# Token-number scatters issued a stage later, and bias products padded from 2 to 128 rows

**Trace summary.** How to read it: one execution, slowest core, us unless ns; L and a number is a source line. 1 busy time by engine, 2 the same in 40 slices (tenths; PEclk the granted TensorE clock), 3 DMA queues, 4 the chain that set the end, 5 groups by cost and what they waited for, 6 DMA issues and landing times. The chain is left out here.

```text
span 2288.9 us, 35082 instructions
## 1 busy us (share of the span) xinstructions
PE 1997.1 (87%) x12074; PEld 1792.9 (78%) x12074; DVE 1258.0 (55%) x2856; ACT 977.1 (43%) x1866; POOL 390.6 (17%) x459
## 2 busy tenths in 40 slices
PE   4764999179996999999999999639699999988998
PEld 3653899157776988989989899538599999978998
DVE  5663555488844555465564555424466666644433
ACT  5762666134434434343343333122466666642111
POOL 0245332322100001010010100110212211102510
PEclk9876999589998999999999999769799999999999
DMA  6762665656424323231431312241677767739651
GB/s 191 184 120 67 191 186 155 164 161 188 153 96 152 110 84 56 69 71 35 85 59 66 75 31 48 54 153 33 213 241 246 235 226 240 246 129 263 189 156 37
DMA packets 150033, 312.29 MB, mean 136 GB/s; under 512 B 39456, under 2 KB 48192, under 8 KB 149898
## 3 DMA queue, kind: packets, MB, share of 16 engines
q1 hardware_dynamic: 103506, 218.51, 31.8%
q0 software_dynamic: 35040, 59.24, 10.4%
q10 hardware_dynamic: 11352, 32.76, 5.0%
HBM read 210.63 MB, written 99.62 MB: 136 GB/s over the span
## 5 line engine op out<-in xcount | busy, mean ns | idle before, releaser
L1810 ACT ACTIVATE q_ex<-q_qp,q_minus 128x376 f32<-128x376 f32 x128 | 73.4, 573 | 334.0 <-PE q_qp L80 334.0
L78 PE MATMUL ex_gu<-ex_x_hi,ex_w_hi 128*128 128x256 f32 x744 | 211.2, 284 | 3.8 <-issue 3.8
L1883 DVE SCALAR_TENSOR_TENSOR q_sq<-q_qp,q_more,q_ex 128x376 f32<-128x376 f32 x128 | 77.8, 608 | 246.8 <-ACT q_ex L1813 246.6
L80 PE MATMUL ex_gu<-ex_x_hi,ex_w_lo 128*128 128x256 f32 x744 | 211.3, 284 | 0.0
L79 PE MATMUL ex_gu<-ex_x_lo,ex_w_hi 128*128 128x256 f32 x744 | 210.6, 283 | 0.0
L78 PE MATMUL q_qp<-q_x_hi,q_wq_hi 128*128 128x376 f32 x512 | 171.7, 335 | 16.6 <-DMA q_kv_lo<-kv_lo 16.1
L79 PE MATMUL q_qp<-q_x_lo,q_wq_hi 128*128 128x376 f32 x512 | 171.7, 335 | 0.0
L80 PE MATMUL q_qp<-q_x_hi,q_wq_lo 128*128 128x376 f32 x512 | 171.6, 335 | 0.0
L78 PE MATMUL q_wp<-q_wo_hi,q_a_hi 128*125 128x512 f32 x384 | 164.1, 427 | 0.0
L79 PE MATMUL q_wp<-q_wo_lo,q_a_hi 128*125 128x512 f32 x384 | 153.5, 400 | 0.0
L80 PE MATMUL q_wp<-q_wo_hi,q_a_lo 128*125 128x512 f32 x384 | 152.6, 397 | 0.0
(11 more groups left out here) (419 smaller groups left out, 5909.2 us busy)
## 6 DMA issues: line engine op xcount, KB each, us to landing
ex_w_raw<-ffn_w SPq DMA_DIRECT2D x31, 1408.0 KB
ex_w_raw<-ffn_w SPq DMA_DIRECT2D x31, 512.0 KB
y<-ex_y ACTq DMA_DIRECT2D x31, 512.0 KB
tok_y<-te_y SPq DMA_DIRECT2D x27, 512.0 KB
tr_raw<-tok_w ACTq DMA_DIRECT2D x18, 448.0 KB, 7.0
xT_hi<-kv_x_hi SPq DMA_DIRECT2D x8, 752.0 KB
xT_lo<-kv_x_lo SPq DMA_DIRECT2D x8, 752.0 KB
q_x_hi<-xT_hi SPq DMA_DIRECT2D x8, 752.0 KB
```

The source lines that it names most:

```text
L78: eng.matmul(out, w_hi, x_hi, start=first, stop=False)
L80: return eng.matmul(out, w_lo, x_hi, start=False, stop=last)
L1810: a.activation(ex[:, z, :], qp[:, z, 0:BN], ACT.Relu, bias=minus[:, h:h + 1], scale=-1.0).then_inc(neg_done, 1)
L1883: v.scalar_tensor_tensor(out=sq[:], in0=qp[:, z, 0:BN], scalar=more[:, h:h + 1], in1=ex[:, z, :], op0=ALU.add, op1=ALU.max).then_inc(sq_do ...
```

**Timings so far.**

| what | value |
|---|---|
| time, median of 3 runs | 2293.91 us (2293.49 to 2297.16) |
| profiled execution: its own time, its span | 2290.6 us, 2288.9 us |
| busy: TensorE, VectorE, ScalarE, GpSimd | 1997.1, 1258.0, 977.1, 390.6 us |
| granted TensorE clock, mean | 0.931 |
| bias products: how many, median of one | 48, 490 ns |
| products of 128 rows beside them, median of one | 394 to 396 ns |
| zero and one fills at the join stage's start, GpSimd, 8 and 128 elements a partition | 0.11, 0.19 us |
| one scatter of token numbers on GpSimd, median | 1182 ns |

**Reference program.**

```python
h = _L0_tok_ref(x, ...)                       # (8, 375, 512)
h = h + _L0_attn_ref(_layernorm(h), ...)
h = h + _L0_ffn_ref(_layernorm(h), ...)

# in the attention
k = hidden_states @ Wk.T + bk                 # 512 columns each
v = hidden_states @ Wv.T + bv
sk = elu_plus_one(k)
kv = jnp.einsum('bhsd,bhse->bhde', sk, v)
...
# in the second mixture of experts (8 experts, the best 2 per token)
weights, indices = jax.lax.top_k(probs, K)
out = jnp.einsum('teh,ehd,te->td', h, w_down, combine)
sh = jax.nn.silu(xf @ shw_gate) * (xf @ shw_up) @ shw_down
out = out + sgate * sh
```

**Patch.** Two edits. The bias rows and their ones get 128 partitions instead of 2; the 126 further rows of `rows2` are zero, filled by GpSimd ahead of the stage's gathers, and the product reads all 128. The loop of scatters in the attention stage stops before the last sequence; that sequence's six scatters are issued by GpSimd at the beginning of the shared stage that follows.

```diff
 # join_phase
-        rows2 = sb("rows2", [2, 2, D], F32R)
-        ones2 = sb("ones2", [2, P], F32R)
+        rows2 = sb("rows2", [P, 2, D], F32R)
+        ones2 = sb("ones2", [P, P], F32R)
...
             nc.gpsimd.memset(ones2[:].bitcast(F32), 1.0).then_inc(pads, 1)
+            nc.gpsimd.memset(rows2[:].bitcast(F32), 0.0).then_inc(pads, 1)
...
-            pe.wait_ge(pads, 10)
+            pe.wait_ge(pads, 11)
...
-            v.scalar_tensor_tensor(out=rows2[:], in0=bias_hi[:].bitcast(F32), scalar=pick[:, 1:2], in1=bias[:],
+            v.scalar_tensor_tensor(out=rows2[0:2], in0=bias_hi[:].bitcast(F32), scalar=pick[:, 1:2], in1=bias[:],
                                    op0=ALU.mult, op1=ALU.add).then_inc(rows_done, 1)
 # attend_phase, GpSimd
-            for s in range(B):
+            for s in range(B - 1):
                 pool.wait_ge(slots_done, s + 1)
 # shared_phase, GpSimd
+            if late is not None:
+                ids_d, ids_out = late
+                for r in range(2):
+                    for t in range(NT - BT, NT):
+                        pool.indirect_dma_start(ids_d, bass.IndirectOffsetOnAxis(ap=routes["slots"][:, r, t:t + 1], axis=0),
+                                                routes["tids"][:, t:t + 1], None).then_inc(ids_out, 16)
 # build
-        shared_phase(nc, fT_hi, fT_lo, ffn_sh1, ffn_sh2, h2, EARLY, routes, "fa")
+        shared_phase(nc, fT_hi, fT_lo, ffn_sh1, ffn_sh2, h2, EARLY, routes, "fa",
+                     late=(ids, ids_out))
```

More of the change, by code:

```diff
@@ L1305, in _ @@
             a.preload_act_table_set("natural_log_exp_and_others")
-            act.wait_ge(pads, 10)
+            act.wait_ge(pads, 11)
             root(0)
@@ L1425, in _ @@
             variance(0)
-            dve.wait_ge(pads, 10)
+            dve.wait_ge(pads, 11)
             dve.wait_ge(bias_in, 32)
@@ L2031, in _, with shared_phase @@
             v.tensor_copy(routes["count"][:], rank[:, 0:E])
-def shared_phase(nc, fT_hi_d, fT_lo_d, w1, w2, h_d, seqs, routes, tag, y_d=None, dst=None):
+def shared_phase(nc, fT_hi_d, fT_lo_d, w1, w2, h_d, seqs, routes, tag, y_d=None, dst=None, late=None):
     KT = D // P
```

**Estimate beforehand.** TensorE was taken to bound the join stage (busy 210.23 of 220 us), GpSimd's scatters the attention stage's end. Savings of 15 (join), 8.6 (scatter issue) and 6 (gap) sum to 30 us: 2264 us, range 2256 to 2277.

**Outcome.** Run time went down by 1.0%.

The changed kernel takes 2271.63 us (median of 4 runs, 2269.64 to 2274.48) against 2294.57 us (2293.49 to 2297.16) before: ratio 0.9899, 95% interval 0.9882 to 0.9916. That is 22.9 us less; the profiled spans are 2288.9 and 2268.0 us, 20.9 us apart.

A forecast was written before the change was run, and what follows sets the result against it.

The forecast's parts named there:

- The bias product's 0.38 us: Join stage: each two-row bias product costs about 0.38 us beyond its place, from switching between 2 and 128 rows; 48 products.
- 16 of 18 us: Join stage: padding removes 48 x 0.38 = 18 us; VectorE, busy 167.54 us, must follow, so 16 were counted.
- The fill of the added rows with zeros, 0.8 us: Join stage start: GpSimd's zero fill ahead of the gathers adds about 0.8 us, estimated from 8- and 128-element fills.
- The 8.6 us: Attention stage's end: issuing the last sequence's six scatters, 1498.31 to 1506.92, leaves the path once moved.
- The gap behind them, counted at 6 us: Attention stage's end: GpSimd stands 11.63 us behind the scatters against 4.16 elsewhere; of 7.5 us difference, 6 should go.
- The yardstick, the 4.16 us at the end of the first stage: First stage's end: GpSimd's standing time where the stage waits for its own scatters, compared with 11.63 us after attention.
- run beside its loads and its products: Shared stage: the moved scatters run alongside its loads and products, so 8.6 us leave the path; no cost was counted.
- its case for a time that is not lower: Whole kernel: bias gap stays, fill adds 0.8 us, scatters delay shared loads equally; 2295 us; chances within 0.2% 0.02, slower 0.01.
- 14.6: Attention stage's end: forecast saving from 8.6 us of scatter issue plus 6 us of the gap behind it.
- 15: Join stage: forecast net saving in us, 16 from the padded bias products with the 0.8 us zero fill set against it.

**Why the prediction came out in its range, with three of its terms off.**

The change saved 22.9 us where 30 were forecast, a time of 2271.63 us against 2264 us and within the range of 2256 to 2277 us. The main cause of the gain is the end of the attention stage: the shared stage's first load comes 1.2 us after VectorE's last instruction there instead of 20.6 us, 19.4 us saved. The rest comes from the bias products, 9.4 us in the two profiles. Beside the shared stage's loads the moved scatters cost 7.8 us of it again. Put in alone, the moved scatters gave a ratio of 0.9943 (0.9923 to 0.9962) and the padding 0.9949 (0.9932 to 0.9967).

- **The bias product's 0.38 us come from its two rows: right.** Padded to 128 rows, the same products start 0.23 us apart through the bias product, and the 1.08 us become 0.70 us. The Trainium skill, TensorEngine Tiling (Array Packing), section Key Properties, says that changing the tiling mode drains TensorE. No run here shows whether a two-row product is such a change of mode; the trace shows that the 0.38 us vanish when 2 rows become 128.
- **The join stage was to gain 16 of 18 us, as VectorE "must follow": too high in the two profiles (9.4 us).** Summed over the stage VectorE had room (167.54 of 220 us). But a sequence that also adds up tokens for later ones keeps it busy 22.6 to 23.0 of its 25.2 to 25.8 us, with ScalarE's answers between. Those sequences went from 25.9 to 26.2 us to 25.2 to 25.8 us; the last two, without those additions, gained 2.0 to 2.2 us each. Some of TensorE's saved time became waits for the low halves of x, the products' input that VectorE makes (6.8 us in all before, 11.4 us after). Behind two such waits of 1.83 and 1.50 us the next products ran at a granted clock of 0.50, the lower of the clock's two levels (1.2 GHz): the bias product took 0.79 us, where it took 0.50 us behind waits of 0.82 us, and the two sequences that began so had a granted clock of 0.94 in the mean. With 3.3 us of VectorE's work taken out of each sequence, the distance from one sequence to the next fell to 23.7 us with 128 rows and was 25.9 us with two, so there the padding was worth 2.1 us per sequence. How far the term was off depends on the profile that is set against it: kernels with the same two-row join stage differ by 5.2 us in it, and the padding put in by itself gave 7.6 to 15.6 us.
- **The fill of the added rows with zeros, 0.8 us: its length nearly right, its place on the path not seen.** It took 0.96 us on GpSimd, and the first gather came 0.7 us later behind the stage's start than before; but the first bias product came 47.4 us behind it, where it was 47.6 us.
- **The 8.6 us in which the six scatters are issued leave the path: right. The gap behind them, counted at 6 us: too low.** It was worth 10.6 us. The drain, the instruction with which GpSimd closes its part of the stage, lasted 10.6 us past the last scatter's issue, because scatters were open; with none open the end takes 1.05 us. The yardstick, the 4.16 us at the end of the first stage, was wrong: that stage waited only 2.1 us for its scatters (issue ended at 209.06, the branch behind the wait came at 211.2). With a wait for the scatters added at the end of the attention stage, they needed 10.8 us there, and the kernel's time was the same as before (ratio 1.0007).
- **The moved scatters "run beside its loads and its products" in the shared stage, at no cost: wrong, and the largest miss.** The scatters held the DMA engines up: the loads moved at 90 and 49 GB/s in stretches where they had moved 354 and 268, ScalarE waited 18.1 us for weights instead of 3.9 once products had begun, and the stage's products took 75.3 us instead of 68.5. With the six scatters held until the first sequence was through, the loads ran at 356 GB/s, the products took 68.5 us again and the kernel 2261.37 us. The prediction had this only as its case for a time that is not lower, where the loads would lose as much as the scatters leave; they cost 7.8 us and the end of the stage gave 19.4.
- The Trainium skill, DMA: Bandwidth & Descriptors, section Issuing engines are not separate DMA queues, says that transfers of SyncE, ScalarE and GpSimd run on the same 16 DMA engines and interleave. The trace agrees: a queue of its own did not keep the scatters apart from SyncE's loads, whose rate fell to 90 GB/s at a DMA share of 1.01.

That the time lies in the range is in part luck. The end of the attention stage gave 4.8 us more than forecast (19.4 against 14.6); the join stage gave 5.6 us less (9.4 against 15) and the shared stage cost 7.8 us for which the sum had nothing. Without the 4.8 us the time would have been some 2276 us, at the edge of the range. Open remains why so few bytes hold the loads up so long; no run tried another size or another spread of the writes.

**What to carry to other kernels.**

A stage that ends right behind scatters pays for their completion, not only for their issue: read the drain of the engine that issued them (the instruction that closes its part of the stage), and put them where another stage's work lies ahead. Then look at what transfers they meet there, and hold them until that stage's first loads have landed; here that is worth another 6.8 us in the trace. When a gap on the busiest engine is closed, take the limit of the next engine from one period of the loop and not from the stage's sum.

**What the runs showed of the hardware that was not expected.**

- The last sequence's six scatters of 125 words of 4 bytes were through 10.2 to 10.8 us after the end of the last issue in three kernels with no loads beside them; beside the shared stage's loads it took 15 us (issue ended at 1499.5, GpSimd's drain, begun at 1492.6, lasted 21.9 us). It is no fixed time: the seventh sequence's six in the changed kernel were through after 7.1 us (issue ended at 1466.4, drain at 1473.5), the last sequence's in a two-row kernel that left out most of two additions in the join stage after 7.4 us, and the first stage's scatters, of two words per token, after 2.1 us. What sets it stays open.
- A two-row product among products of 128 rows costs 0.38 us beyond its place, though its own row shows only 490 ns against 395.
- Kernels with the same two-row join stage took 273.8, 277.7 and 279.0 us for it, with a granted clock of 1.00 or 0.94 in the same sequences.
